# Grams of one sample on four column quarters, and a new order in the head of a DLRM tower

**Trace summary.** The page is one execution under the profiler, slowest core; times in us unless marked ns, Lnnn a source line. Parts: engine busy times, 40 slices in busy tenths (PEclk is TensorE's granted clock), DMA queues, the critical chain, the costliest instruction groups (busy, mean ns, idle before and its releaser), DMA issues.

```text
span 391.9 us, 9369 instructions
## 1 busy us (share of the span) xinstructions
PE 352.2 (90%) x4074; PEld 311.1 (79%) x4074; DVE 237.5 (61%) x276; ACT 126.8 (32%) x311; POOL 263.1 (67%) x280
## 2 busy tenths in 40 slices
PE   0735799995999999999999999999999999999997
PEld 0725689985997889787998888787997889688777
DVE  3846989985567647575766657476666547313231
ACT  2341434432244324132334323222443223134221
POOL 5785777777777777777777777777777777750000
PEclk9986999999899999999999999999999999999999
DMA  6994493442332224533333323532343223210000
GB/s 170 258 246 131 104 314 80 107 110 66 92 80 80 84 67 97 130 79 69 95 83 83 81 64 94 134 82 69 95 98 79 77 54 83 54 49 3 2 2 0
DMA packets 19843, 36.70 MB, mean 94 GB/s; under 512 B 6389, under 2 KB 9077, under 8 KB 19802
## 3 DMA queue, kind: packets, MB, share of 16 engines
q0 software_dynamic: 8704, 17.84, 18.3%
q1 hardware_dynamic: 11098, 18.26, 17.6%
HBM read 36.07 MB, written 0.01 MB: 92 GB/s over the span
## 4 chain that ended last, share of the span: by engine, by line
PE 73%; POOL 11%; DMA 6%; issue 5%; SPq 2%; DVE 1%; ACT 0%
PE psB L387 28%; PE psG L413 12%; POOL E L296 11%; PE psB L466 9%; PE psB L473 7%; PE psB L373 7%; DMA oidx<-hot_idx 6%; PE psB L459 4%; PE psB L426 4%; PE psB L480 2%; SPq L316 2%; PE psB L442 2%; DMA E<-tbl,gidx 1%; DVE one_hot L649 0%; ACT ET L590 0%
## 5 line engine op out<-in xcount | busy, mean ns | idle before, releaser
L296 POOL DMA_INDIRECT E<-tbl,gidx x272 | 262.3, 964 | 86.6 <-issue 82.0
L649 DVE TENSOR_TENSOR one_hot<-oidx,psR 125x1024 fp32r<-125x1024 int32 (+1 forms) x152 | 176.7, 1189 | 85.7 <-PE psB L387 71.6
L387 PE MATMUL psB<-one_hot,tab_hi 125*128 125x256 f32 x592 | 160.2, 305 | 25.6 <-DVE one_hot L649 13.4
L387 PE MATMUL psB<-one_hot,tab_lo 125*128 125x256 f32 x592 | 150.1, 287 | 0.0
L387 PEld LDWEIGHTS psB<-one_hot,tab_hi 125*128 125x128 f32 x592 | 116.1, 196 | 29.3 <-issue 26.9
L387 PEld LDWEIGHTS psB<-one_hot,tab_lo 125*128 125x128 f32 x592 | 116.4, 197 | 0.7 <-issue 0.5
L413 PE MATMUL psG<-ET 128*52 128x52 f32 x2048 | 62.0, 214 | 6.0 <-issue 4.5
L570 ACT COPY ET<-psB 128x512 f32<-128x512 f32 (+3 forms) x80 | 44.2, 572 | 69.8 <-PE psB L373 69.6
L413 PEld LDWEIGHTS psG<-ET 128*52 128x52 f32 x2048 | 54.5, 128 | 15.2 <-issue 8.7
L373 PE MATMUL psB<-ident,E 128*128 128x128 f32 x272 | 42.5, 279 | 4.8 <-DMA E<-tbl,gidx 4.6
L599 ACT COPY S<-psG 116x208 f32<-116x208 f32 x64 | 21.3, 333 | 69.3 <-PE psG L413 60.5
(11 more groups left out here) (41 smaller groups left out, 156.0 us busy)
## 6 DMA issues: line engine op xcount, KB each, us to landing
oidx<-hot_idx SPq DMA_DIRECT2D x32, 256.0 KB, 3.7
E<-tbl,gidx POOLq DMA_INDIRECT x272
ET<-tbl SPq DMA_DIRECT2D x3, 448.0 KB
dense<-dense_pairs SPq DMA_DIRECT2D x8, 128.0 KB, 4.1
oidx<-hot_idx SPq DMA_DIRECT2D x8, 128.0 KB, 3.2
Zd<-dense_rows SPq DMA_DIRECT2D x4, 256.0 KB, 3.1
UH<-tbl SPq DMA_DIRECT2D x2, 448.0 KB
S<-tbl SPq DMA_DIRECT2D x2, 448.0 KB
```

Source lines behind the costliest of these rows:

```text
L296: nc.gpsimd.indirect_dma_start(E[:, n % SLOTS, i, :], None, gathered[feature_and_tile(n, i)[0]], bass.IndirectOffsetOnAxis(ap=gidx[:, 4 * ...
L387: product = nc.tensor.matmul(bank[:, t % 2 * DUO:(t % 2 + 1) * DUO], tab[0:ROWS_P, TABLE_BASE[t] + k0 + i, :], one_hot[0:ROWS_P, m % RING, ...
L649: nc.vector.tensor_tensor(one_hot[0:ROWS_P, m % RING, 0:many], ids, rows, ALU.is_equal).then_inc(hot_full[m % RING], 1)
```

**Timings so far.**

| what | value |
|---|---|
| time, median of 3 runs | 394.78 us (394.6 to 396.48) |
| the profiled execution | 393.75 us, span 391.9 us |
| TensorE matmul busy (PE) | 352.2 us, 90% of the span |
| weight load busy (PEld) | 311.1 us, 79% |
| VectorE / ScalarE / GpSimd busy | 237.5 / 126.8 / 263.1 us |
| chain that ended last | PE 73%, POOL 11%, DMA 6%, issue 5% |

**Computes.**

```python
# 2048 samples, 26 tables, rows of 128 floats; everything in float32
e = jnp.stack([tbl_0[ids[:, 0]], ..., tbl_25[ids[:, 25]]], axis=1)
combined = jnp.concatenate([r_dense_output[:, None, :], e], axis=1)      # 27 features per sample
interactions = jnp.einsum('bfd,bgd->bfg', combined, combined)            # the gram of each sample
iu, ju = jnp.triu_indices(27, k=1)
z = jnp.concatenate([r_dense_output, interactions[:, iu, ju]], axis=1)
h = jnp.concatenate([z, r_dense_output], axis=1)
h = jnp.maximum(h @ W_top1 + b_top1, 0.0)
h = jnp.maximum(h @ W_top2 + b_top2, 0.0)
y = h @ W_top3
```

**Patch.** The gram is taken per sample: a matmul of 26 by 26 columns for each of the four samples of a group, each on its own quarter of the columns. `ET` holds the features of a sample next to each other. A bank takes 16 groups in place of 8, so there are half as many bank fills. ScalarE copies a whole bank out in one instruction; VectorE's masked copy, and the mask, are gone. The copies into `ET` and out of the turned columns follow the new layout. In the head, the ids of the hot tables are loaded between the tables (after tables 1, 3, 5 and 7), the two banks are cleared first, the splits of tables 0 and 1 stand between the first one-hots, one-hots are built ahead of the later splits, and TensorE takes all high parts of a chunk before the low ones.

```diff
-    PAIR = 2
-    M = PAIR * (F - 1)
-    LANE = P // 2
-    MT = LANE + M
+    M = F - 1
+    LANE = P // GROUP
+    MT = P - LANE + M
-    G_SIZE = 8
+    G_SIZE = 16
+    HEAD_IDS = {1: 1, 3: 2, 5: 3, 7: 4}
...
-            return (grams[:2] + first[:1] + grams[2:] + first[1:2] + second[:2] + first[2:] + second[2:])
+            return (grams[:1] + first[:1] + grams[1:] + first[1:2] + second[:2] + first[2:] + second[2:])
...
-            steps += grams[i:i + 1] + hots[i:i + 1]
+            steps += hots[i:i + 1] + grams[i:i + 1]
...
-        ET = sb("ET", [P, ET_RING, TILE_J, 2, F, PAIR], f32)
+        ET = sb("ET", [P, ET_RING, TILE_J, GROUP, F], f32)
...
+            def load_next_oidx(n):
+                if n >= ID_RING:
+                    d, fill = divmod(n - ID_RING, HOT_FILLS)
+                    m = chunk_number(d, FILL_LAST[fill])
+                    sp.wait_ge(hot_full[m % RING], m // RING + 1)
+                load_oidx(n)
...
                 if h == 2:
-                    load_oidx(1)
                     load_dense(0)
-            for n in range(2, ID_RING):
-                load_oidx(n)
+                if h in HEAD_IDS:
+                    load_next_oidx(HEAD_IDS[h])
...
                 if d == 0 and k0 == 0:
-                    pe.wait_ge(lo_ready, t + 1)
+                    pe.wait_ge(hi_ready, t + 1)
                 pe.wait_ge(hot_full[m % RING], m // RING + 1)
-                for i in range(many):
-                    for tab in (tab_hi, tab_lo):
+                for tab in (tab_hi, tab_lo):
+                    if d == 0 and k0 == 0 and tab is tab_lo:
+                        pe.wait_ge(lo_ready, t + 1)
+                    for i in range(many):
...
-                    for q in range(GROUP // PAIR):
-                        two = ET[:, tile % ET_RING, j, q].rearrange("p f s -> p (f s)")
+                    for q in range(GROUP):
                         gram = nc.tensor.matmul(psG[g % 2][q * LANE:q * LANE + M, a * M:(a + 1) * M],
-                                                two[:, 0:M], two[:, PAIR:], start=True, stop=True)
+                                                ET[:, tile % ET_RING, j, q, 0:M],
+                                                ET[:, tile % ET_RING, j, q, 1:F], start=True, stop=True)
...
-            def empty_gram_first(d, i):
+            def empty_gram(d, i):
                 g = gram_number(d, i)
                 act.wait_ge(G_full[g % 2], g // 2 + 1)
-                nc.scalar.copy(gram_rows(d, i), gram_samples(g, 0)).then_inc(G_first[g % 2], 1)
+                nc.scalar.copy(gram_rows(d, i),
+                               psG[g % 2][0:MT, 0:G_SIZE * M].rearrange("p (a f) -> p a f", a=G_SIZE)
+                               ).then_inc(G_out[g % 2], 1)
...
-            def empty_gram(d, i):
-                g = gram_number(d, i)
-                dve.wait_ge(G_first[g % 2], g // 2 + 1)
-                mine = second[0:MT, :].bitcast(i32).unsqueeze(2).to_broadcast([MT, G_SIZE, F - 1])
-                nc.vector.copy_predicated(gram_rows(d, i), mine, gram_samples(g, 1)).then_inc(G_out[g % 2], 1)
...
+            for psum in psG:
+                nc.vector.memset(psum[:, :], 0.0).then_inc(G_cleared, 1)
...
             for m in range(RING):
                 build_one_hot(m)
-            split_table(0)
-            split_table(1)
-            for psum in psG:
-                nc.vector.memset(psum[:, :], 0.0).then_inc(G_cleared, 1)
+                if m % 2:
+                    split_table(m // 2)
```

More of the change, by code:

```diff
@@ L197, in dlrm_program @@
         ident = sb("ident", [P, P], f32)
-        second = sb("second", [P, 1], f32)
         S = sb("S", [P, P, F - 1], f32)
@@ L218, in dlrm_program @@
         psG = [pb(f"psG{i}", [P, 512], f32) for i in range(2)]
-        raw_ET = ET[:, ET_RING - 1].rearrange("p j h f s -> p (j h f s)")
+        raw_ET = ET[:, ET_RING - 1].rearrange("p j s f -> p (j s f)")
         raw_S, raw_w2 = S[:, :, :].rearrange("p j f -> p (j f)"), w2[:, :, :].rearrange("p k n -> p (k n)")
@@ L247, in dlrm_program @@
         zeroed, ident_ready, row_id_ready = sem("zeroed"), sem("ident_ready"), sem("row_id_ready")
-        row_int_ready, second_ready = sem("row_int_ready"), sem("second_ready")
+        row_int_ready = sem("row_int_ready")
         hi_ready, lo_ready = sem("hi_ready"), sem("lo_ready")
@@ L253, in dlrm_program @@
         bank_full, bank_out = sems("bank_full", BANKS), sems("bank_out", BANKS)
-        G_full, G_first, G_out = sems("G_full", 2), sems("G_first", 2), sems("G_out", 2)
+        G_full, G_out = sems("G_full", 2), sems("G_out", 2)
         G_cleared = sem("G_cleared")
@@ L344, in _ @@
                         n = step[1] * HOT_FILLS + FILL_LAST.index(step[2]) + ID_RING
[L345 to L348, removed]
+                        if max(HEAD_IDS.values()) < n < DUOS * HOT_FILLS:
+                            load_next_oidx(n)
                             if n == HOT_FILLS + 1:
@@ L510, in copy_out @@
             return nc.scalar.copy(sbuf, psum) if eng is nc.scalar else nc.vector.tensor_copy(sbuf, psum)
-        def gram_samples(g, q):
-            return psG[g % 2][0:MT, 0:G_SIZE * M].rearrange("p (a f s) -> p a f s", a=G_SIZE, s=PAIR)[:, :, :, q]
         def gram_rows(d, i):
@@ L525, in empty_columns @@
                 at = block[0] - COLUMNS[b][0]
[L526 to L529, removed]
+                turned = bank[rows, at * P:(at + n) * P].rearrange("p (c s f) -> p s c f", c=n, s=GROUP)
+                copied = copy_out(eng, turned[:, :, :, 0:high],
+                                  U[rows, :, base:base + n * high].rearrange("p s (c f) -> p s c f", c=n))
             copied.then_inc(emptied, 1)
@@ L560, in features @@
             def features(tile, f, n):
-                return ET[:, tile % ET_RING].rearrange("p j h f s -> p f j h s")[:, f:f + n]
+                return ET[:, tile % ET_RING].rearrange("p j s f -> p f j s")[:, f:f + n]
             def empty_gathered(n):
@@ L571, in empty_gathered @@
                         features(tile, 1 + feature_and_tile(n, i)[0], many),
-                        bank[:, i * P:(i + many) * P].rearrange(
-                            "p (f j h s) -> p f j h s", f=many, h=2, s=PAIR))
+                        bank[:, i * P:(i + many) * P].rearrange("p (f j s) -> p f j s", f=many, s=GROUP))
                 copied.then_inc(emptied, 1)
@@ L580, in place_dense @@
                                             dense[:, d % 2, half * P:(half + 1) * P].rearrange(
-                                                "p (j h s) -> p j h s", h=2, s=PAIR))
+                                                "p (j s) -> p j s", s=GROUP))
                 placed.then_inc(dense_out, 1)
@@ L591, in empty_hot @@
                         features(2 * d + half, 1 + NG + first, many),
-                        psB[bank][:, 0:many * DUO].rearrange(
-                            "p (f t j h s) -> p t f j h s", f=many, t=2, h=2, s=PAIR)[:, half])
+                        psB[bank][:, 0:many * DUO].rearrange("p (f t j s) -> p t f j s", f=many, t=2, s=GROUP)[:, half])
                 copied.then_inc(bank_out[bank], 1)
-            def empty_gram_first(d, i):
+            def empty_gram(d, i):
                 g = gram_number(d, i)
                 act.wait_ge(G_full[g % 2], g // 2 + 1)
-                nc.scalar.copy(gram_rows(d, i), gram_samples(g, 0)).then_inc(G_first[g % 2], 1)
+                nc.scalar.copy(gram_rows(d, i),
+                               psG[g % 2][0:MT, 0:G_SIZE * M].rearrange("p (a f) -> p a f", a=G_SIZE)
+                               ).then_inc(G_out[g % 2], 1)
             def round_pairs(u, piece, kp):
@@ L628, in _ @@
                     elif step[0] == "gram":
-                        empty_gram_first(step[1], step[2])
+                        empty_gram(step[1], step[2])
                     elif step[0] == "C" and on_scalar(step[3]):
@@ L697, in _ @@
                     if step[0] == "hot":
+                        m = chunk_number(step[1], step[2]) + RING
+                        if m < DUOS * CHUNKS:
+                            build_one_hot(m)
                         if step[1] == 0 and step[2] % 2 == 0 and built_tables < NS:
@@ L700, in _ @@
                             built_tables += 1
[L701 to L705, removed]
                     elif step[0] == "C" and not on_scalar(step[3]):
```

**Estimate beforehand.** TensorE's work was taken to set the end: grams, turns and head sum to 15 to 27 us less, but GpSimd's gathers let some 12 us survive, plus 1 to 3; predicted 382 us, range 376 to 397.

**Outcome.** The edit cost 4.4% of the run time.

The change made the kernel slower: 415.2 us median against 395.95 us of the kernel before, ratio 1.0436 with a 95% interval of 1.0378 to 1.0495. The profiled execution took 413.53 us with a span of 411.7 us, 19.8 us more than the span of before; its mean granted clock was 0.966 of full speed, against 0.983.

What follows compares the result with a forecast made beforehand.

Steps and rivals of the forecast that it cites:

- issue at 10 ns sets the pace: Grams on TensorE: 4096 short records at 10 ns, 41 us against 62.0 us; 12 to 20 us less counted.
- The strongest way to the other side: Grams: each record costs 25 ns whatever its columns, 50 us more, time about 437 us; slower overall given 0.17.
- The small term beside it: TensorE's turns: 122 rows in place of 116 cost 5% of 16.1 us, 0.8 us.
- VectorE's 25.2 us of masked copies: VectorE: its masked copies lie off TensorE's path, so removing them brings nothing by itself.
- should remove 4 to 8 us: Head: ids loaded between tables and a start on the high part cut TensorE's waits by 4 to 8 us.
- 12 us of gain: GpSimd's gathers: last turn not before about 353 us, so at most some 12 us survive, plus 1 to 3.

**Why the prediction was wrong.**

The change cost 4.4%, mainly because the grams came in bursts of 128 matmul records that TensorE ran faster than its instructions arrived. With the bursts cut to 64 records, and the records and the layout as they were, the ratio to the kernel before fell from 1.0436 to 1.0139; moving the bursts ahead of the one-hot matmuls that they had followed, without cutting them, gave 1.0486. TensorE's idle time that ended within 1.2 to 1.7 us after the transfer of a block of instructions was 23.3 us in the changed kernel, 19.7 us with only the order moved, 9.5 us with the bursts cut, and nothing in the kernel before. The second cause is the new layout, which nearly doubled ScalarE's copies into `ET`: with short bursts, putting the old one back took the ratio from 1.0139 to 0.996. With long bursts it gave 1.0378 in place of 1.0436, and there the intervals overlap.

**The grams, "issue at 10 ns sets the pace: 4096 x 10 = 41 us ... I count 12 to 20" us less.** This is the step that failed, and it failed twice.

First, the sum set a pace against a busy time. Busy time also holds the 0.2 us that the last record of each piece of a burst takes. Before the change a fill was 32 records:

```profile
215.92 0.98 PE L413 MATMUL psG<-ET 128*52 128x52 f32 x32
```

Without the 0.21 us of the last one that is 24.8 ns a record, or 50.8 us for 2048, so even 10 ns a record promised some 10 us and not 12 to 20. Busy time fell by 9.1 us (62.0 to 52.9 us). The pace itself was nearly right: 126 records in 1.51 us, less the 0.19 us that the last one takes, are 10.6 ns a record, and over all pieces, with idle time taken out, it was 11.6 ns.

Second, and this turned the sign, the pace was read from the first nine records of a fill and multiplied by 4096, as if instructions were there without end. They were not: idle time of TensorE without any wait rose from 4.8 to 26.4 us, most of it in stops inside the fills; between two such stops, where they were counted, lay 128 records. Busy time and the rise in idle time together come to (52.9 + 21.6) / 4096 = 18 ns a record, more than half of before's 62.0 / 2048 = 30 ns, so twice the records cost more. The Trainium skill's page "TensorEngine Tiling (Array Packing)", section "Instruction Overhead", gives each matmul about 60 cycles of overhead on this chip however few its columns; inside the bursts this case's trace shows less, 10.6 ns, or 25 cycles of the 2.4 GHz clock. The strongest way to the other side, named as 25 ns for every record and 437 us, thus had the right direction and the wrong mechanism: the records came faster than that, and the time went into the stops.

The small term beside it, 0.8 us for turning 122 rows in place of 116, measured 3.1 us (16.1 to 19.2 us), and 1.2 us with short bursts (17.3 us).

**What a stop costs beyond itself.** After one stop the granted clock fell. In the changed kernel the stretches around the stop at 319 us show (length, busy times by engine, granted clock as the third number from the end):

```profile
319.00:321.20 2.20, 0.15 (x1) 0.00 (x0) 0.00 (x0) 0.45 (x1) 0.00 (x0) 1.00 0.00 0
321.20:325.50 4.30, 4.29 (x12) 2.96 (x13) 0.00 (x0) 1.17 (x1) 2.83 (x3) 0.60 0.14 34
```

In the second stretch the mean granted clock was 0.60, so most of it ran at 1.2 GHz, and matmuls of 512 columns took 0.63 us instead of 0.40; from 325.50 to 330.00 us it was 1.00 again. After the stop of 2.10 us that ended at 224.37 us the clock stayed at 1.00. Over the whole kernel the mean fell from 0.983 to 0.966. That is not the main cause: the kernel with only the order moved had a mean of 0.983 in its profiled run, as the kernel before, and took 409.5 us in it, against 393.75 us. Nor does the lower clock alone explain why total busy time stayed at 352.2 us although the grams gave back 9.1: at 0.983 and 0.987 the kernels with the order moved and with short bursts were still busy for 349.0 and 349.9 us, so the clock accounts for some 2 to 3 us of it, and the rest was not separated.

**The layout, left out of the sum.** The prediction counted VectorE's 25.2 us of masked copies as off the path, and no run shows a gain from their going. It did not count the copies into `ET`, which in the new layout write single floats 108 bytes apart in place of pairs: 69.6 us of ScalarE became 127.8 us. ScalarE was busy 43% of the span, so this too looked off the path. With short bursts the layout was worth 1.8% of the time (1.0139 to 0.996), some 7 us, and TensorE's waits for gathered rows came to 12.3 us with the new layout and 6.9 us with the old one; by which way the copies bring these waits about is not shown. With long bursts the difference, 0.6%, is not clear of the noise.

**The head, "should remove 4 to 8 us".** The waits for one-hots and tables fell by 25.5 - 14.2 = 11.3 us, more than forecast. It was worth nothing that could be measured: the head's change alone on the kernel before gave a ratio of 1.0018 (0.9961 to 1.0076), with TensorE's wait for gathered rows up from 4.6 to 11.4 us. The prediction had named GpSimd's gathers as the limit, but put it at 12 us of gain, from the distance between the last gather and the last turn. That distance is work of TensorE in a fixed order, and not slack: with the shorter head the last turn moved from 364.56 to 362.36 us only. In the changed kernel the gathers in turn were held up by TensorE: they waited 18.1 us for its turns, against 2.5 us before.

**What stays open.** The length of the bursts was varied with little else; that the stops are the arrival of instructions is read from the traces: no wait at the place, 128 records and as many weight loads between two stops, blocks of 256 instructions, and a block's transfer that ended 1.2 to 1.6 us ahead of 17 of the 21 stops' ends. What keeps the transfers at least 3.37 us apart, and what happens between the end of one and the next matmul, is not shown. With short bursts 15.4 us of idle time without a wait remained, and 12.8 us with the old layout as well; 5.9 and 5.1 us of these did not follow a block's transfer, and what they are is open. Single-sample grams then were no measurable gain over pair grams.

**What to carry to other kernels.**

A pace read from a few records holds for a long burst only if instructions arrive as fast: when a change doubles the number of instructions, look for "issue" idle time inside a group that has no wait, count the records between two such stops, and look for an instruction block that landed shortly before each. Compare a pace with a pace and a busy time with a busy time. Cutting the bursts and setting long matmuls between them took back most of what the long bursts had lost. When a layout is turned for the sake of one reader, cost every writer of it too, also on an engine that is half idle.

**What the runs showed of the hardware.**

- Matmuls of 26 columns on four column quarters began 10.6 ns apart in one burst and 11.6 ns on the mean of all, each with its weight load, as long as instructions lasted; stops of up to 3.1 us stood among them, in two places 128 records apart.
- TensorE's instructions came in blocks of 16,384 bytes, one for 256 instructions, each in 0.88 to 1.47 us and at least 3.37 us after the one before; 17 of the 21 stops without a wait ended 1.2 to 1.6 us after one had landed.
- ScalarE copying 512 floats per partition took 643 ns where it wrote two floats side by side and 1218 ns where it wrote single ones. The Trainium skill's page "SBUF — State Buffer", section "Door 1: The DMA port swizzle", says that full bandwidth needs at least two accesses to the same 16-byte line; the two durations agree with that. TensorE's reads of 26 columns with a stride of two floats were hardly slower: 53.1 us of gram time against 52.9 with long bursts, 54.3 against 52.9 with short ones.
- A stop of 2.06 us was followed by a stretch of 4.3 us whose mean granted clock was 0.60; after another, of 2.10 us, the clock stayed at 1.00.
